# A recommendation tower: which block's embeddings come by gather and which by a onehot product, and how the ids lie

**Profile.** The page is one execution under the profiler, slowest core; times in us unless marked ns, Lnnn a source line. Parts: engine busy times, 40 slices in busy tenths (PEclk is TensorE's granted clock), DMA queues, the critical chain, the costliest instruction groups (busy, mean ns, idle before and its releaser), DMA issues.

```text
span 382.8 us, 14063 instructions
## 1 busy us (share of the span) xinstructions
PE 336.6 (88%) x6290; PEld 318.9 (83%) x6290; DVE 262.5 (69%) x471; ACT 151.8 (40%) x262; POOL 268.4 (70%) x274
## 2 busy tenths in 40 slices
PE   0677988789999999999999999999999999773786
PEld 0667878779899989899999999899999998652786
DVE  3798569499789787868878787888787873101111
ACT  2372353413553435434452355334634345212414
POOL 6888777777777777777777777777777777772110
PEclk9999998889999999999999999999999999865789
DMA  7995344426433643253335342354226211620310
GB/s 168 251 247 117 104 104 148 132 91 198 115 86 76 197 114 84 64 199 87 105 72 191 92 114 70 110 161 123 73 61 210 78 51 54 215 72 25 149 32 1
DMA packets 33925, 44.40 MB, mean 116 GB/s; under 512 B 19051, under 2 KB 25832, under 8 KB 33866
## 3 DMA queue, kind: packets, MB, share of 16 engines
q1 hardware_dynamic: 24314, 25.96, 23.7%
q0 software_dynamic: 8512, 17.31, 16.6%
q10 hardware_dynamic: 1040, 0.24, 0.3%
HBM read 32.99 MB, written 10.49 MB: 114 GB/s over the span
## 4 chain that ended last, share of the span: by engine, by line
PE 59%; POOL 13%; DVE 8%; issue 7%; DMA 6%; SPq 3%; ACT 3%; ACTq 0%
PE p_pick L468 31%; POOL emb L401 13%; PE p_gram L490 9%; PE p_mlp L497 7%; PE p_turn L444 5%; DVE onehot L857 4%; DMA work<-in_tbl 4%; PE p_mlp L519 4%; SPq L265 3%; DVE parts L863 3%; PE p_mlp L536 1%; DMA gram_dram<-work 1%; PE p_turn L519 1%; PE p_pick L497 1%; DMA emb<-in_tbl,idx 1%
## 5 line engine op out<-in xcount | busy, mean ns | idle before, releaser
L401 POOL DMA_INDIRECT emb<-in_tbl,idx x262 | 265.1, 1012 | 80.7 <-issue 77.4
L857 DVE TENSOR_SCALAR onehot<-ids_wide,row_no 125x513 fp32r<-125x513 uint16 (+3 forms) x382 | 224.8, 644 | 52.3 <-PE p_pick L468 48.3
L468 PE MATMUL p_pick<-onehot,parts 125*128 125x256 f32 x1248 | 173.7, 292 | 21.7 <-DVE parts L863 17.2
L468 PEld LDWEIGHTS p_pick<-onehot,parts 125*128 125x128 f32 x1248 | 159.0, 195 | 24.2 <-issue 15.7
L675 ACT ACTIVATE emb_t<-p_pick 128x512 f32<-128x512 f32 (+1 forms) x46 | 39.7, 862 | 82.0 <-PE p_pick L468 81.7
L490 PE MATMUL p_gram<-emb_t 128*27 128x27 f32 x4096 | 56.9, 198 | 7.7 <-issue 5.5
L490 PEld LDWEIGHTS p_gram<-emb_t 128*27 128x27 f32 x4096 | 47.8, 110 | 18.9 <-issue 10.3
L681 ACT ACTIVATE emb_t<-p_turn 128x512 f32<-128x512 f32 x60 | 43.6, 728 | 21.4 <-PE p_turn L444 21.4
L444 PE MATMUL p_turn<-ident,emb 128*128 128x128 f32 x256 | 40.9, 284 | 8.6 <-DMA emb<-in_tbl,idx 8.5
L700 ACT ACTIVATE work<-p_gram 128x432 f32<-128x432 f32 x32 | 16.9, 528 | 60.0 <-PE p_gram L490 56.1
L444 PEld LDWEIGHTS p_turn<-ident,emb 128*128 128x128 f32 x256 | 29.8, 145 | 10.4 <-DMA emb<-in_tbl,idx 9.8
(11 more groups left out here) (39 smaller groups left out, 101.1 us busy)
## 6 DMA issues: line engine op xcount, KB each, us to landing
gram_dram<-work SPq DMA_DIRECT2D x8, 864.0 KB, 3.9
work<-in_tbl SPq DMA_DIRECT2D x9, 480.0 KB
emb<-in_tbl,idx POOLq DMA_INDIRECT x262, 3.4
ids_wide<-in_ids_p SPq DMA_DIRECT2D x30, 129.0 KB
gram_dram<-work SPq DMA_DIRECT2D x8, 416.0 KB, 5.0
work<-gram_dram SPq DMA_DIRECT2D x84, 29.2 KB
ids_wide<-in_ids_p SPq DMA_DIRECT2D x9, 128.2 KB
emb<-in_tbl SPq DMA_DIRECT2D x2, 480.0 KB
```

Of the source, the lines that this page charges most:

```text
L401: pool.indirect_dma_start(emb[:, h, slot], None, tables[f], bass.IndirectOffsetOnAxis(idx[:, b, h, at:at + 1], 0),).then_inc(landed, 16)
L468: last = pe.matmul(p_pick[w % 2][:, cols], rows, onehot[:, hot, cols], start=c == 0 and part == 0 and n == tables_of(w)[0], stop=c == CHUN ...
L857: dve.tensor_scalar(onehot[:, made % ONEHOTS, 0:runs * run], ids, row_no[0:ROWS, number:number + 1], None, ALU.is_equal)\
```

**Old kernel.**

| what | before |
|---|---|
| time, median of 3 (lowest to highest) | 381.95 us (381.75 to 383.94) |
| the profiled execution: time, span | 384.59 us, 382.8 us |
| TensorE (PE) busy, weight loads (PEld) | 336.6 us (88%), 318.9 us (83%) |
| VectorE (DVE) busy | 262.5 us (69%) |
| ScalarE (ACT) busy | 151.8 us (40%) |
| GpSimd (POOL) busy | 268.4 us (70%) |
| mean granted TensorE clock | 0.951 of full |
| engines with the greatest part of the chain that ended last | PE 59%, POOL 13% |

**Task.**

```
e = stack([tbl_f[ids[:, f]] for f in range(27)], axis=1)     # 2048 x 27 x 128
z = einsum('bfd,bgd->bfg', e, e)[:, tril_i, tril_j]           # 351 pairs of each sample
h = concatenate([z, dense_ctx], axis=1)                       # 367 columns
h = maximum(h @ W_top1 + b_top1, 0)                           # 512
h = maximum(h @ W_top2 + b_top2, 0)                           # 256
y = h @ W_top3                                                # 2048 x 1
```

**Change tried.**

- Block 0 picks from all eleven tables, as the other blocks do. Its six extra gathers, their turns and copies go; 18 onehots and the products of banks 4 and 5 come in. Ids, counters and the order of the first step follow.
- The picked tables are laid out in 128 partitions instead of 125 (padded with zero rows by the host, so 8 rows a partition of the small ones, 10 of the large one), and each piece is one transfer instead of two.
- The last four pieces use three staging slots instead of two, and are loaded ahead of the second block's ids.
- Ids lie in runs with gaps from block 1 on instead of block 2.

```diff
@@ -18,9 +18,9 @@
 HALVES = BLOCK // P
-ROWS = 125
-WIDE = 120
-SMALL, LARGE = 1000 // ROWS, 1250 // ROWS
+
+ROWS = P
+SMALL, LARGE = -(-1000 // ROWS), -(-1250 // ROWS)
 PICKED = [f for f in range(F) if VOCAB[f] == 1000] + [VOCAB.index(1250)]
 GATHERED = [f for f in range(F) if f not in PICKED]
 PLACES = GATHERED + PICKED
@@ -44,12 +44,6 @@
 IDS_WIDE = 3 * (171 + 1)
 IDS_LAST = 3 * (87 + 1)
 IDS_ALL = (PBANKS - 1) * IDS_WIDE + IDS_LAST
-
-PBANKS_0 = 4
-STEPS_0 = SMALL * PBANKS_0
-EXTRA = PLACES[NG + 2 * PBANKS_0:]
-TURNS_0 = TURNS + HALVES
-
 QUADS = 4
 SPAN = BLOCK // QUADS
 HSPAN = P // QUADS
@@ -68,10 +62,9 @@
-
 PIECES = [(n, 0, SMALL) for n in range(NS)] + [(NS, 0, SMALL), (NS, SMALL, LARGE - SMALL)]
 STAGES = 3
-SLOT = [0, 1, 2, 3, 4, 0, 1, 2, 0, 0, 0, 1]
+SLOT = [0, 1, 2, 3, 4, 0, 1, 2, 0, 1, 2, 1]
 BEFORE = [SLOT[:i].count(slot) for i, slot in enumerate(SLOT)]
 FREED = [max([j + 1 for j in range(i) if SLOT[j] == slot], default=0) for i, slot in enumerate(SLOT)]
 W_PIECES = ZCHUNKS + 2
@@ -89,7 +82,7 @@
 def ids_of(b, w):
-    return PLAIN[w] if b < 2 else RUNS[w]
+    return PLAIN[w] if b < 1 else RUNS[w]
 def row_of(place, p):
@@ -115,7 +108,7 @@
         def sem(name):
             return ctx.enter_context(nc.semaphore(name))
-        idx = sb("idx", [P, BLOCKS, HALVES, NG + len(EXTRA)], i32)
+        idx = sb("idx", [P, BLOCKS, HALVES, NG], i32)
         emb = sb("emb", [P, HALVES, NG, D], f32)
         emb_t = sb("emb_t", [P, BLOCK, ROWS_T], f32)
         parts = sb("parts", [ROWS, NS, 2, SMALL, D], f32r)
...
@@ -200,23 +192,19 @@
         def chunk_no(b, w, c):
-            return (STEPS_0 + (b - 1) * STEPS if b else 0) + FIRST[w] + c + 1
+            return b * STEPS + FIRST[w] + c + 1
         def all_chunks(b, w):
             return chunk_no(b, w, CHUNKS[w] - 1)
         def banks_copied(b, w):
-            return (PBANKS_0 + (b - 1) * PBANKS if b else 0) + w + 1
-
-        def last_bank(b):
-            return PBANKS - 1 if b else PBANKS_0 - 1
+            return b * PBANKS + w + 1
         def turns_done(b, h, g):
-
-            return (TURNS_0 + (b - 1) * TURNS + h * GROUPS if b else h * (GROUPS + 1)) + g + 1
+            return b * TURNS + h * GROUPS + g + 1
         def last_turn(b, h):
-            return turns_done(b, h, GROUPS - 1 if b else GROUPS)
+            return turns_done(b, h, GROUPS - 1)
         def units_done(b, v):
             return b * UNITS + v + 1
@@ -280,8 +268,7 @@
                     sp.wait_ge(piece_split, FREED[i])
                 rows = tables[PICKED[n]].rearrange("(p c) d -> p (c d)", p=ROWS)
                 cols = slice(first * D, (first + chunks) * D)
-                sp.dma_start(slot(i)[0:WIDE], rows[0:WIDE, cols]).then_inc(piece_in[SLOT[i]], 16)
-                sp.dma_start(slot(i)[WIDE:ROWS], rows[WIDE:ROWS, cols]).then_inc(piece_in[SLOT[i]], 16)
+                sp.dma_start(slot(i), rows[:, cols]).then_inc(piece_in[SLOT[i]], 16)
             def load_weight(i):
                 if i < 2:
@@ -341,12 +328,14 @@
             load_piece(5)
             sp.dma_start(idx[:, 1:BLOCKS], ids_g[:, 1:BLOCKS]).then_inc(idx_in[1], 16)
             load_piece(6)
+            load_wide(0, 4)
             load_piece(7)
-            load_wide(1, 4)
-            load_wide(1, 5)
+            load_wide(0, 5)
+            load_piece(8)
+            load_piece(9)
             wide_ahead(1, 0)
             wide_ahead(1, 1)
-            load_piece(8)
+            load_piece(10)
             load_piece(11)
             with nc.allow_non_contiguous_dma(reason="small vectors, one value per partition"):
                 sp.dma_start(w3_sb[:], w3.rearrange("(k p) o -> p (k o)", p=P)).then_inc(vectors_in, 16)
@@ -354,9 +343,11 @@
                 sp.dma_start(b2_sb[:], b2.rearrange("(k p) -> p k", p=P)).then_inc(vectors_in, 16)
             wide_ahead(1, 2)
             wide_ahead(1, 3)
-            load_piece(9)
-            load_piece(10)
-            for i in range(W_PIECES):
+            load_weight(0)
+            load_weight(1)
+            wide_ahead(1, 4)
+            wide_ahead(1, 5)
+            for i in range(2, W_PIECES):
                 load_weight(i)
             def step(b):
@@ -395,31 +386,25 @@
             pool.affine_select(out=ident[:], in_=ident[:], compare_op=ALU.not_equal, fill=1.0, base=0,
                                pattern=[[-1, P]], channel_multiplier=1).then_inc(ident_made, 1)
-            def gather(b, h, place, slot, landed):
-                f = PLACES[place]
-                at = place if place < NG else NG + EXTRA.index(f)
+            def gather(b, h, n):
                 pool.indirect_dma_start(
-                    emb[:, h, slot], None, tables[f], bass.IndirectOffsetOnAxis(idx[:, b, h, at:at + 1], 0),
-                ).then_inc(landed, 16)
+                    emb[:, h, n], None, tables[PLACES[n]], bass.IndirectOffsetOnAxis(idx[:, b, h, n:n + 1], 0),
+                ).then_inc(gathered[h][n // GROUP], 16)
             pool.wait_ge(idx_in[0], 16)
-            for h in range(HALVES):
-                if h == 1:
-
-                    pool.wait_ge(piece_split, 5)
-                for n in range(NG):
-                    gather(0, h, n, n, gathered[h][n // GROUP])
-                pool.wait_ge(turned, turns_done(0, h, 0))
-                for k in range(len(EXTRA)):
-                    gather(0, h, F - len(EXTRA) + k, k, gathered_extra[h])
-            pool.wait_ge(idx_in[1], 16)
-            for b in range(1, BLOCKS):
+            for b in range(BLOCKS):
+                if b == 1:
+                    pool.wait_ge(idx_in[1], 16)
                 for h in range(HALVES):
+                    if b == 0 and h == 1:
+
+                        pool.wait_ge(piece_split, 5)
                     for g in range(GROUPS):
-
-                        pool.wait_ge(turned, last_turn(0, h) if b == 1 else turns_done(b - 1, h, g))
+                        if b > 0:
+
+                            pool.wait_ge(turned, turns_done(b - 1, h, g))
                         for n in range(g * GROUP, (g + 1) * GROUP):
-                            gather(b, h, n, n, gathered[h][g])
+                            gather(b, h, n)
             pool.wait_ge(z_split, LAST * ZCHUNKS)
             pool.wait_ge(gram_stored, BLOCKS * 16)
@@ -444,17 +429,9 @@
                     last = pe.transpose(p_turn[r % 2][:, k * P:(k + 1) * P], emb[:, h, g * GROUP + k], ident[:])
                 last.then_inc(turned, 1)
-            def turn_extra(h):
-                pe.wait_ge(gathered_extra[h], 16 * len(EXTRA))
-                r = last_turn(0, h)
-                pe.wait_ge(turned_copied, r - 2)
-                for k in range(len(EXTRA)):
-                    last = pe.transpose(p_turn[r % 2][:, k * P:(k + 1) * P], emb[:, h, k], ident[:])
-                last.then_inc(turned, 1)
-
             def pick(b, w, chunks=None):
                 chunks = range(CHUNKS[w]) if chunks is None else chunks
-                if b == (0 if w < PBANKS_0 else 1):
+                if b == 0:
                     pe.wait_ge(piece_split, 2 * w + 2)
                 if chunks[0] == 0 and banks_copied(b, w) > 2:
                     pe.wait_ge(picked_copied, banks_copied(b, w) - 2)
...
@@ -541,26 +518,31 @@
             all_of, fore, hind = range(FILL), range(0, FILL // 2), range(FILL // 2, FILL)
             def first_step():
-                for w in range(PBANKS_0):
+                for w in range(GROUPS):
                     pick(0, w)
                     turn(0, 0, w)
-                turn_extra(0)
-                grams(0, 0, all_of)
-                pick(1, 0)
-                grams(0, 1, all_of)
-                pick(1, 1)
+                pick(0, 4)
                 turn(0, 1, 0)
+                pick(0, 5)
                 turn(0, 1, 1)
+                pick(1, 0, range(0, 2))
+                grams(0, 0, fore)
+                pick(1, 0, range(2, 5))
+                grams(0, 0, hind)
+                pick(1, 0, range(5, SMALL))
+                turn(0, 1, 2)
+                grams(0, 1, fore)
+                pick(1, 1, early)
+                grams(0, 1, hind)
+                pick(1, 1, late)
+                turn(0, 1, 3)
                 pick(1, 2)
-                turn(0, 1, 2)
-                pick(1, 3)
-                turn(0, 1, 3)
+                pick(1, 3, early)
+                grams(0, 2, fore)
+                pick(1, 3, late)
                 pick(1, 4)
-                turn_extra(1)
-                pick(1, 5, range(0, 4))
-                grams(0, 2, fore)
-                pick(1, 5, range(4, LARGE))
                 grams(0, 2, hind)
+                pick(1, 5)
             def step(b):
@@ -662,7 +644,7 @@
         @block.scalar
         def _(act):
             def high_of_piece(i):
-                act.wait_ge(piece_in[SLOT[i]], 32 * (BEFORE[i] + 1))
+                act.wait_ge(piece_in[SLOT[i]], 16 * (BEFORE[i] + 1))
```

(64 more changed lines are left out.)

**Forecast.** GpSimd's gathers and nearly full TensorE were taken to set the end together. The last turn 9 us earlier, plus about 1 us for imperfect overlap, gave 382 − 9 + 1 = 374.0 us, range 370.5 to 378.5.

**After the run.** Run time went up by 0.71%.

The change makes the kernel slightly slower. The median is 385.62 us (382.63 to 388.40, 20 runs) against 382.71 us (380.43 to 385.84, 20 runs) for the kernel before, a ratio of 1.0071 with a 95% interval of 1.0049 to 1.0092, or about +2.7 us. Forecast were 374 us. Medians in this document are of all executions, while ratios and their intervals leave out those that count as slow (one of the 20 here, up to three of ten in the experiments), so the two can differ a little.

What follows compares the result with a forecast made beforehand.

Steps and rivals of the forecast that it cites:

- the forecast last turn: TensorE's last step: without waits its work up to the last turn is about 14 us, giving 340 us instead of 348.99.
- a forecast 325.5: TensorE's last step: it would begin near 325.5 us, where it was 324.30 before.
- a shorter gather queue ends the kernel earlier: GpSimd: six gathers removed save 7.5 us, gapped ids about 3 more; the last gather starts near 336 us.
- the second step would begin only 1 to 2 us later: First step: VectorE's idle time about equals 17 us of added onehots, so its work ends at 78 us, against 77.3.
- the silent term: VectorE, first step: 34 us of block-1 onehots and weight splits directly follow the first block's end at 44 us.
- the strongest way to the other side: Second block's onehots take 41 us instead of 34, TensorE starts everything 8 to 10 us late, time ends at 383 us.
- the gapped onehots cost 10.4 us and give back 3 us in the gathers: Second block: 40 gapped onehots add 10.4 us on VectorE; gathers, no longer lengthened by compact ones, save 3 us.
- one transfer a piece saves tenths of a microsecond: Loading of table pieces: one transfer for each piece saves only some tenths of a microsecond.
- the tail behind the last turn is untouched: End of the kernel: what follows TensorE's last turn stays as before, so a turn 9 us earlier counts.

**Why the prediction was wrong.**

**The main cause.** The change moves the limit of the kernel from GpSimd's gather queue to TensorE, and makes TensorE late. Its six gathers fewer and its gapped ids bring the last gather from 346.48 to 336.80 us, but VectorE's added work in the first step lets the second step begin at 86.58 us instead of 78.13. TensorE, busy 39.6 to 40.0 us of every 40 between 100 and 300 us, carries this to the last step (331.62 us instead of 324.30), so that 9.5 us pass from the start of the last gather until TensorE takes it up, where it was 2.5 us. With only the second block's ids made compact again, the second step began at 79.29 us and the kernel took 380.37 us, 1.07% less than before the change instead of 0.71% more: these gapped ids alone cost 6.8 us by the ratios to the kernel before, 5.3 us by the medians.

Of the 8.5 us at the second step, 7.3 are thus the gapped ids. The rest of the change nets 1.2 us, but it is a sum of two larger terms. The tables in 128 partitions and in one transfer a piece, put alone into the kernel before, brought the second step 3.9 us forward. By difference, and if the parts add up, the first block's 18 added onehots and the new order of the first step cost about 5 us. No run takes these two apart.

In the profiled execution the end of the grams, 356.1 us, is 9.0 us behind what the forecast last turn (340 us) and the tail of before would have given. Of these, 6.1 us are the late last step (331.62 us against a forecast 325.5) and 2.7 us the longer tail.

**That a shorter gather queue ends the kernel earlier: right.** With nothing but the six extra gathers left out of the kernel before, it took 375.92 us, 6.5 us less, where 7.5 us were counted for the gathers. The last gather was forecast at 336 us and started at 336.80. And the kernel before with nothing changed but the tables in 128 partitions and one transfer a piece began its second step 3.9 us earlier and was no faster (383.81 us), as the last gather stayed where it was.

**That the second step would begin only 1 to 2 us later, as VectorE had idle time for 17 us of onehots: wrong, and this decided the outcome.** The first block's onehots ended at 44.3 us as forecast (44), and from there to the second step VectorE worked 33.9 us as forecast (34). What failed is the silent term: it also idled 7.5 us, 4.4 of them waiting for TensorE and 3.1 for ScalarE's part of the weights, and the onehots of the second step began at 85.70 us and not at 78. TensorE and VectorE are coupled through five onehot buffers and each runs its own fixed order. From 48 to 61 us TensorE had grams and turns between the products and VectorE waited; from 62 us on VectorE had the other 34 of the 50 onehots and three weight splits to do, the first sixteen onehots at 0.66 us each, and TensorE waited or ran at VectorE's pace. A sum of one engine's busy time is a lower bound for such a pair. With the turn that waited 2.87 us for its gather moved back by one bank, VectorE's waits for TensorE fell from 4.4 to 1.3 us, the second step began 3.2 us earlier and the kernel took 383.13 us, 2.8 us less by the ratios. The loss named as the strongest way to the other side, 41 us for the second block's onehots and weights instead of 34, is what came: 41.4 us (44.3 to 85.7), and its 383 us were short of 385.62 by 2.6 us. A slower kernel had been given a chance of 0.04.

**That the gapped onehots cost 10.4 us and give back 3 us in the gathers: right in size, wrong as a sum of independent terms.** VectorE's busy time rose by 9.5 us with them (278.3 against 268.8 us), and by 9.2 in the kernel before (271.7 against 262.5). The gathers gave back 2.6 us in the kernel before and 3.3 us in the kernel after, counted over the stretch in which the ids differ. Over the whole run the difference of their busy time was 6.3 and 1.1 us; what is beyond the stretch arose where the compared kernels do the same. So the return was alike in both, and the price was not: the gapped ids made the kernel before 1.7 us faster (381.23 us) and cost the kernel after 5 to 7 us. In the first the gathers set the end, and the second step moved by only 3.9 us; in the second TensorE sets the end, and the second step moved by 7.3 us. The Trainium skill says in "SBUF — State Buffer", section "Who interferes with whom", that when a VectorE instruction in a 2-port mode comes first, it has the port pair that it shares with GpSimd for the whole instruction, and GpSimd is blocked. With the compact and with the gapped ids in the kernel after, sixteen compact onehots took 6.65 us and sixteen gapped ones 10.56 us, and the gathers between 44 and 80 us took 1.10 us on average beside the compact ones and 0.96 us beside the gapped ones. This fits the rule if only the compact onehots run in a 2-port mode, which no row here shows.

**That one transfer a piece saves tenths of a microsecond: wrong.** With it and the 128 partitions, the first product came 2.1 us earlier (10.92 against 12.98 us). In the kernel before with this part alone it was 2.2 us, and 3.9 us at the second step. So it hid part of the delay in the kernel after: without it the forecast of the second step would have missed by more than the 7 us by which it did, and that is luck.

**That the tail behind the last turn is untouched: wrong in the profiled execution.** The last turns were 2.7 us earlier, the last grams ended at the same 356.1 us: they took 7.9 us instead of 5.2, with two issue pauses instead of one. The clock is not the reason: between 345 and 357 us TensorE was granted 0.52 of its full clock before and 0.78 after (1.00 is 2.4 GHz, 0.50 is 1.2 GHz). The instruction queue of the profile moved 0.82 MB in 50 pieces, 16.4 KB each, and the pauses are 127 products apart. One such piece moved at 349.15 us and one at 353.15 us, just where the two pauses began (at 349.15 and 353.19 us). In the last grams of all eight profiled executions there are ten such pauses, and each ended 2.3 to 2.8 us after a piece had moved. The Trainium skill has in "Runtime: NRT & Kernel Launch", section "Instruction fetch mechanics", that instructions come in blocks of 16 KiB, 256 instructions; at two instructions for a product (weight load and matmul) this is close to the distance seen. It also calls the cost mostly hidden; behind these short products it was not, with up to 2.60 us for one. That the pauses are fetches is read from the traces and not isolated. How many fall into the last 256 products depends on the count of products ahead of them. In the kernel before and its three variants there is one, after 135 or 136 products, and the grams took 5.2 to 5.5 us. In the kernel after the places are after 91 and 218 products: with both pauses the grams took 7.9 us, and 7.7 us in the run with compact ids. In the run with the one turn moved, the first piece moved at 343.15 us, 2.3 us before the grams began, and they ran over this place without a pause (4.4 us). Moving the places by 168 extra products left the time at 383.65 us, within the uncertainty. What this term is worth in a typical run stays open, and so does where the net +2.7 us between the medians arises, since the profiled spans are equal.

**What to carry to other kernels.**

Where an unbroken queue and a full engine end close to each other, shortening the queue gains at most the distance until the other engine takes over, and a cost put on that engine's start counts nearly in full (7.3 us at the second step were 5 to 7 us at the end). Ask of every added microsecond not whether the engine has idle time, but whether its neighbour can use what it makes at that moment: with five buffers between two engines of fixed order, 7.5 us of idle time stayed in a stretch that was to be solid work. Try the parts of a change singly in both kernels: here one of them (the gapped ids) changed the time by -1.7 us before and by +5 to +7 us after the limit had moved. And where two traces are compared, compare the stretch that was edited: sums over the whole run said 6.3 and 1.1 us for a return of 2.6 and 3.3 us.

**What the hardware showed that was not expected.**

- The place of a gather in time scatters by 1 to 3 us between kernels that do the same: with only the second block's ids changed, the gathers differed by 2.1 us ahead of that stretch in one pair of kernels and moved by a further 2.8 us behind it in the other. Beside the changed onehots themselves the difference was 3.3 and 2.6 us.
- A piece of 125 partitions in two transfers (120 and 5) delayed the first table more than its size does: as one transfer of 128 partitions, with 2.4% more bytes, it was in ScalarE's hands at 7.02 us instead of 8.12, and the second at 8.35 instead of 10.41. With this part alone in the kernel before it was 6.89 and 8.19 us. Whether the second transfer or the number of partitions is the reason was not tried.
- TensorE pauses for 1.4 to 2.6 us within a long row of 27-column products, 127 products apart, without any wait in the program; at each a 16.4 KB piece of the instruction queue had moved 2.3 to 2.8 us before the row went on. Whether a given one of these points costs anything depended on when its piece moved: in the kernel after it moved at the point itself, twice (4.93 us together), and with one turn moved 280 us earlier the first piece moved 2.3 us before the row began and cost nothing (one pause of 1.76 us was left).
